# Putting queries and keys into 32-row stripes: products with 0/1 matrices, or transfers within SBUF

## The diff under test

The weights of queries and keys are permuted once by ScalarE (`aqk_sb`), so that the rows of the product are sorted by half (two groups), then by head, column and group. The step `stack` now exists twice per batch (one per half, two groups together) and is run by SyncE alone: 24 transfers from `qk_hi` and `qk_lo` into `qs` and `ks`, each with 16 source rows of 512 numbers. The ring holds three halves in place of three groups. `smax` uses 24 rows, `soft` 26, where both used 32. The ones in `ks` are set once by a memset. One wait is added ahead of the Tanh in layer 0's `finish`.

```diff
-STACK_BEFORE = 7.92
+STACK_BEFORE = 14.0
...
-        d[1, "stack", AQ, g] = max(start + every * fills_each * g - STACK_BEFORE, d[1, "qk", AK] + 0.1)
-        d[1, "stack", AK, g] = max(start + every * fills_each * g - STACK_BEFORE / 2, d[1, "qk", AK] + 0.2)
+        if g % 2 == 0:
+            d[1, "stack", g // 2] = max(start + every * fills_each * g - STACK_BEFORE, d[1, "qk", AK] + 2.0)
...
+            def stack(s):
+
+                n, _, _, half = s
+                now = 2 * n + half
+                if now >= RING:
+
+                    n_old, half_old = divmod(now - RING, 2)
+                    old = (n_old, 1, "soft", 2 * half_old + 1, NT - 1, 0)
+                    b = fills(old)[0]
+                    sp.wait_ge(filled[b], fill(old, b))
+                for k, (dst, parts) in enumerate(((qs, Q_PARTS), (ks, K_PARTS))):
+                    sp.wait_ge(emptied[MISC[1]], fill((n, 1, "qk", AQ + k), MISC[1]))
+                    for j in range(HG):
+                        rows = slice(32 * j + 16 * half, 32 * j + 16 * half + 16)
+                        for i, part in enumerate(parts):
+                            first = 32 * j + DK * i
+                            sp.dma_start(dst[first:first + DK, now % RING].bitcast(F32),
+                                         (qk_hi, qk_lo)[part][rows, k, :].bitcast(F32)).then_inc(stacked[now % RING], 16)
...
-                elif kind == "stack":
-
-                    k, g = which[0] - AQ, which[1]
-                    pe.wait_ge(emptied[MISC[1]], fill((n, 1, "qk", which[0]), MISC[1]))
-                    if s == (0, 1, "stack", AQ, 0):
-                        pe.wait_ge(s_select, NG)
-                        pe.wait_ge(s_late, 4)
-                    ps = room(s, misc)
-                    mm(ps[:], select_sb[:, 2 * k, g, :], qk_hi[:, k, :], start=True, stop=False)
-                    mm(ps[:], select_sb[:, 2 * k + 1, g, :], qk_lo[:, k, :], start=False, stop=True).then_inc(filled[misc], 1)
...
-                    if (q, pair) == (0, 0):
-                        pe.wait_ge(emptied[MISC[1]], fill((n, 1, "stack", AK, g), MISC[1]))
-                    b, slot = fills(s)[0], (NG * n + g) % RING
+                    now = (NG * n + g) // 2
+                    if (q, pair) == (0, 0) and g % 2 == 0:
+                        pe.wait_ge(stacked[now % RING], STACKED * (now // RING + 1))
+                    b = fills(s)[0]
...
-                        rows = slice(32 * (PAIR * pair + i), 32 * (PAIR * pair + i) + 32)
-                        last = mm(ps[:, i * T:(i + 1) * T], qs[rows, slot, q * P:(q + 1) * P], ks[rows, slot, :], start=True, stop=True)
+                        rows = slice(32 * (PAIR * pair + i), 32 * (PAIR * pair + i) + KROWS)
+                        last = mm(ps[:, i * T:(i + 1) * T], qs[rows, now % RING, g % 2, q * P:(q + 1) * P], ks[rows, now % RING, g % 2, :],
+                                  start=True, stop=True)
...
+                    act.wait_ge(expd_done, 13 * n + LEVEL["cross128"])
...
-                elif kind == "stack":
-                    slot = (NG * n + which[1]) % RING
-                    free_slot(n, which[1])
-                    if which[0] == AQ:
-                        A(qs[:, slot, :], content(s, misc)[:], ACT.Copy).then_inc(emptied[misc], 1)
-                    else:
-                        A(ks[:, slot, :], content(s, misc)[:], ACT.Identity, bias=cols_sb[:, COL_KONE:COL_KONE + 1]).then_inc(emptied[misc], 1)
```

More of the change, by code:

```diff
@@ L47 @@
 RING = 3
+Q_PARTS, K_PARTS = (0, 1, 0), (0, 0, 1)
+KROWS = DK * len(Q_PARTS)
 DUO = 2
@@ L66 @@
 MIX_W, MIX_K, MIX_V, MIX_R, MIX_G = range(5)
-COL_X, COL_MIX, COL_DECAY, COL_U, COL_LNW, COL_LNB, COL_KONE = 0, 1, 6, 7, 8, 9, 10
+COL_X, COL_MIX, COL_DECAY, COL_U, COL_LNW, COL_LNB = 0, 1, 6, 7, 8, 9
 WR, WK, WV, WG, WO, AQ, AK, AV, AO = range(9)
@@ L190 @@
         (0, 1, 'soft', 3, 2, 1): np.float64(-0.079), (0, 1, 'soft', 3, 3, 0): np.float64(1.347), (0, 1, 'soft', 3, 3, 1): np.float64(3.473),
-        (0, 1, 'stack', 5, 0): np.float64(3.613), (0, 1, 'stack', 5, 1): np.float64(-2.507), (0, 1, 'stack', 5, 2): np.float64(-6.167),
-        (0, 1, 'stack', 5, 3): np.float64(-4.233), (0, 1, 'stack', 6, 0): np.float64(2.145), (0, 1, 'stack', 6, 1): np.float64(-1.762),
-        (0, 1, 'stack', 6, 2): np.float64(-1.453), (0, 1, 'stack', 6, 3): np.float64(-5.624), (0, 1, 'up', 0): np.float64(-18.902),
+        (0, 1, 'up', 0): np.float64(-18.902),
         (0, 1, 'up', 1): np.float64(-0.071), (0, 1, 'up', 10): np.float64(1.911), (0, 1, 'up', 11): np.float64(-2.573),
@@ L238 @@
         (1, 1, 'soft', 3, 2, 0): np.float64(2.37), (1, 1, 'soft', 3, 2, 1): np.float64(-1.194), (1, 1, 'soft', 3, 3, 0): np.float64(-2.932),
-        (1, 1, 'soft', 3, 3, 1): np.float64(0.128), (1, 1, 'stack', 5, 0): np.float64(-0.284), (1, 1, 'stack', 5, 1): np.float64(-2.566),
-        (1, 1, 'stack', 5, 2): np.float64(-3.72), (1, 1, 'stack', 5, 3): np.float64(0.388), (1, 1, 'stack', 6, 0): np.float64(-1.501),
-        (1, 1, 'stack', 6, 1): np.float64(1.393), (1, 1, 'stack', 6, 2): np.float64(-4.12), (1, 1, 'stack', 6, 3): np.float64(1.355),
+        (1, 1, 'soft', 3, 3, 1): np.float64(0.128),
         (1, 1, 'up', 0): np.float64(-0.042), (1, 1, 'up', 1): np.float64(-1.548), (2, 0, 'cross128'): np.float64(0.014),
@@ L303 @@
         (2, 1, 'soft', 3, 2, 0): np.float64(1.718), (2, 1, 'soft', 3, 2, 1): np.float64(-0.106), (2, 1, 'soft', 3, 3, 0): np.float64(-0.612),
-        (2, 1, 'soft', 3, 3, 1): np.float64(0.24), (2, 1, 'stack', 5, 0): np.float64(1.918), (2, 1, 'stack', 5, 1): np.float64(-2.78),
-        (2, 1, 'stack', 5, 2): np.float64(1.213), (2, 1, 'stack', 5, 3): np.float64(-4.439), (2, 1, 'stack', 6, 0): np.float64(2.143),
-        (2, 1, 'stack', 6, 1): np.float64(-2.915), (2, 1, 'stack', 6, 2): np.float64(-0.259), (2, 1, 'stack', 6, 3): np.float64(-3.397),
+        (2, 1, 'soft', 3, 3, 1): np.float64(0.24),
         (2, 1, 'up', 0): np.float64(0.937), (2, 1, 'up', 1): np.float64(0.217), (2, 1, 'up', 10): np.float64(0.032),
@@ L352 @@
         (3, 1, 'soft', 3, 2, 1): np.float64(-0.345), (3, 1, 'soft', 3, 3, 0): np.float64(-0.767), (3, 1, 'soft', 3, 3, 1): np.float64(-0.065),
-        (3, 1, 'stack', 5, 0): np.float64(0.491), (3, 1, 'stack', 5, 1): np.float64(-3.186), (3, 1, 'stack', 5, 2): np.float64(-0.277),
-        (3, 1, 'stack', 5, 3): np.float64(0.899), (3, 1, 'stack', 6, 0): np.float64(3.614), (3, 1, 'stack', 6, 1): np.float64(-2.308),
-        (3, 1, 'stack', 6, 2): np.float64(0.529), (3, 1, 'stack', 6, 3): np.float64(3.428), (3, 1, 'up', 0): np.float64(-1.941),
+        (3, 1, 'up', 0): np.float64(-1.941),
         (3, 1, 'up', 1): np.float64(0.938), (4, 0, 'cross128'): np.float64(0.435), (4, 0, 'cross256'): np.float64(-0.87),
@@ L417 @@
         (4, 1, 'soft', 3, 2, 0): np.float64(-0.927), (4, 1, 'soft', 3, 2, 1): np.float64(0.599), (4, 1, 'soft', 3, 3, 0): np.float64(2.912),
-        (4, 1, 'soft', 3, 3, 1): np.float64(1.418), (4, 1, 'stack', 5, 0): np.float64(2.385), (4, 1, 'stack', 5, 1): np.float64(1.987),
-        (4, 1, 'stack', 5, 2): np.float64(1.905), (4, 1, 'stack', 5, 3): np.float64(0.431), (4, 1, 'stack', 6, 0): np.float64(2.301),
-        (4, 1, 'stack', 6, 1): np.float64(2.111), (4, 1, 'stack', 6, 2): np.float64(0.948), (4, 1, 'stack', 6, 3): np.float64(0.879),
+        (4, 1, 'soft', 3, 3, 1): np.float64(1.418),
         (4, 1, 'up', 0): np.float64(1.48), (4, 1, 'up', 1): np.float64(0.585), (4, 1, 'up', 10): np.float64(1.234),
@@ L465 @@
         (5, 1, 'soft', 3, 2, 0): np.float64(13.825), (5, 1, 'soft', 3, 2, 1): np.float64(7.345), (5, 1, 'soft', 3, 3, 0): np.float64(-5.93),
-        (5, 1, 'soft', 3, 3, 1): np.float64(-9.519), (5, 1, 'stack', 5, 0): np.float64(3.184), (5, 1, 'stack', 5, 1): np.float64(-9.008),
-        (5, 1, 'stack', 5, 2): np.float64(-3.102), (5, 1, 'stack', 5, 3): np.float64(-5.598), (5, 1, 'stack', 6, 0): np.float64(0.489),
-        (5, 1, 'stack', 6, 1): np.float64(1.567), (5, 1, 'stack', 6, 2): np.float64(2.601), (5, 1, 'stack', 6, 3): np.float64(1.819),
+        (5, 1, 'soft', 3, 3, 1): np.float64(-9.519),
         (5, 1, 'up', 0): np.float64(0.188), (5, 1, 'up', 1): np.float64(1.421),
@@ L508 @@
         (0, 1, 'soft', 3, 1, 1): np.float64(-1.099), (0, 1, 'soft', 3, 2, 0): np.float64(2.495), (0, 1, 'soft', 3, 2, 1): np.float64(-1.459),
[L509 to L512, removed]
+        (0, 1, 'soft', 3, 3, 0): np.float64(-4.3), (0, 1, 'soft', 3, 3, 1): np.float64(-1.438),
+        (0, 1, 'up', 0): np.float64(-20.76), (0, 1, 'up', 1): np.float64(2.24),
         (0, 1, 'up', 10): np.float64(-4.079), (0, 1, 'up', 11): np.float64(-1.025), (0, 1, 'up', 12): np.float64(-1.072),
@@ L541 @@
         (1, 1, 'soft', 3, 2, 0): np.float64(2.776), (1, 1, 'soft', 3, 2, 1): np.float64(2.244), (1, 1, 'soft', 3, 3, 0): np.float64(-4.574),
-        (1, 1, 'soft', 3, 3, 1): np.float64(-1.084), (1, 1, 'stack', 5, 0): np.float64(0.785), (1, 1, 'stack', 5, 1): np.float64(-3.732),
```

(104 more changed lines are left out.)

## The program it belongs to

```python
norm = 1.0 / np.sqrt(KEY_DIM)                       # KEY_DIM = 8, N_HEADS = 16
Q = jnp.einsum('bsd,hdk->hbsk', q, W_query)
K = jnp.einsum('bsd,hdk->hbsk', q, W_key)
V = jnp.einsum('bsd,hdv->hbsv', q, W_val)
scores = norm * jnp.einsum('hbqk,hbnk->hbqn', Q, K)
attn = jax.nn.softmax(scores, axis=-1)
heads = jnp.einsum('hbqn,hbnv->hbqv', attn, V)
out = jnp.einsum('hbqv,hve->bqe', heads, W_out)
```

## Baseline

| what | value |
|---|---|
| time, median of 3 runs | 2451.52 us (2449.38 to 2457.73) |
| span of the profiled execution | 2438.9 us |
| TensorE matmuls (PE) busy | 2118.0 us, 87% |
| VectorE (DVE) busy | 1544.5 us, 63% |
| ScalarE (ACT) busy | 1154.7 us, 47% |
| GpSimd (POOL) busy | 1242.1 us, 51% |
| DMA, mean rate | 102 GB/s |

### Profiler output for the unedited kernel

The page is one execution under the profiler, slowest core; times in us unless marked ns, Lnnn a source line. Parts: engine busy times, 40 slices in busy tenths (PEclk is TensorE's granted clock), DMA queues, the critical chain, the costliest instruction groups (busy, mean ns, idle before and its releaser), DMA issues. The chain is left out here.

```text
span 2438.9 us, 48854 instructions
## 1 busy us (share of the span) xinstructions
PE 2118.0 (87%) x16602; PEld 1357.5 (56%) x16602; DVE 1544.5 (63%) x3351; ACT 1154.7 (47%) x1877; POOL 1242.1 (51%) x1364
## 2 busy tenths in 40 slices
PE   2576899999899999998899989999899989898884
PEld 1463456566565655666565655656565656554452
DVE  2226576686758576776668586776768486665551
ACT  0122345555455545555455545554455545454442
POOL 3144617455753756555753756564753747434503
PEclk5776699999999999999999999998999899998797
DMA  3330132433333342534334332433333333331241
GB/s 113 114 94 14 50 93 94 132 102 117 117 110 109 108 117 89 146 97 120 111 113 117 104 114 88 138 100 115 109 113 112 98 118 93 114 90 39 61 137 53
DMA packets 308754, 248.16 MB, mean 102 GB/s; under 512 B 31040, under 2 KB 300064, under 8 KB 308512
## 3 DMA queue, kind: packets, MB, share of 16 engines
q1 hardware_dynamic: 292128, 211.46, 29.2%
q0 software_dynamic: 16384, 33.59, 4.7%
HBM read 195.77 MB, written 48.10 MB: 100 GB/s over the span
## 5 line engine op out<-in xcount | busy, mean ns | idle before, releaser
L2411 DVE TENSOR_REDUCE rowmax<-bank_s 128x2 f32<-128x1024 f32 x508 | 619.4, 1219 | 214.5 <-PE bank_s L1858 212.8
L2028 ACT ACTIVATE probs<-bank_st 128x1024 f32<-128x1024 f32 x508 | 518.9, 1022 | 303.5 <-PE bank_st L1876 300.3
L1698 PE MATMUL bank_x<-xT_sb,wbuf 128*128 128x128 f32 x2944 | 437.3, 292 | 58.2 <-DVE hid L2293 34.0
L1698 PEld LDWEIGHTS bank_x<-xT_sb,wbuf 128*128 128x128 f32 x2944 | 378.3, 198 | 175.0 <-DVE hid L2293 83.4
L2172 POOL DMA_INDIRECT yg<-ys_d,index x256 | 250.7, 979 | 273.4 <-issue 198.1
L1858 PE MATMUL bank_s<-ks,qs 32*128 32x512 f32 x1016 | 264.5, 516 | 21.9 <-DVE rowmax L2411 20.3
L2293 DVE SCALAR_TENSOR_TENSOR hid<-hid,bank_x 128x512 f32<-128x512 f32 x224 | 148.7, 664 | 204.2 <-ACT hid L1958 201.7
L1876 PE MATMUL bank_st<-qs,ks 32*128 32x512 f32 x1016 | 265.2, 517 | 10.9 <-ACT probs L2028 10.3
L1890 PE MATMUL bank_pv<-probs,v 128*32 128x512 f32 x2048 | 263.8, 635 | 4.2 <-ACT probs L2028 4.0
L2301 DVE TENSOR_TENSOR hid<-hid,bank_x 128x512 f32<-128x512 f32 x224 | 148.8, 664 | 143.7 <-PE bank_x L1698 118.1
L1716 PE MATMUL bank_x<-wbuf,hid 128*128 128x128 f32 x1472 | 218.5, 293 | 13.2 <-DVE hid L2301 13.0
(11 more groups left out here) (237 smaller groups left out, 3464.2 us busy)
## 6 DMA issues: line engine op xcount, KB each, us to landing
wbuf<-up SPq DMA_DIRECT2D x368, 128.0 KB
wbuf<-gate SPq DMA_DIRECT2D x368, 128.0 KB
wbuf<-down SPq DMA_DIRECT2D x368, 128.0 KB
xs_sb<-xs_d SPq DMA_DIRECT2D x80, 256.0 KB
ys_d<-y_sb SPq DMA_DIRECT2D x80, 256.0 KB, 3.0
xn<-x SPq DMA_DIRECT2D x16, 256.0 KB, 3.8
x<-x SPq DMA_DIRECT2D x16, 256.0 KB, 3.5
yg<-ys_d,index POOLq DMA_INDIRECT x256
```

The lines of the kernel that those rows point to most:

```text
L1698: last = mm(ps[:, (FT * i + f) * P:(FT * i + f + 1) * P], wbuf[:, load % WRING, part, f * P:(f + 1) * P], rows, start=True, stop=True)
L2028: A(probs[:, pair_slot(n, g, k, pair)].rearrange("p i c -> p (i c)"), content(s, b)[:], ACT.Exp).then_inc(emptied[b], 1)
L2411: v.reduce_max(peaks[:, PAIR * pair:PAIR * pair + PAIR, q], ps, AX).then_inc(emptied[b], 1)
```

## Measured

New time over old: 1.142, so slower.

The changed kernel takes 2798.47 us (median of 4 runs, 2796.05 to 2802.47), the kernel before 2450.62 us on the same chip. The ratio is 1.142, with a 95% interval of 1.1393 to 1.1447.

A forecast was written before the change was run, and what follows sets the result against it. The prediction took TensorE to bound the kernel where the change acts; -81 us for removed products, +65 for first-half waits and +8 for second halves gave about -8 us, hence 2443 us, with a range of 2365 to 2530.

The forecast's parts named there:

- TensorE's time is the price of the products, 81 us saved: On TensorE's line: removing 128 pairs of 0/1 products at 0.63 us each saves 81 us.
- A busy share of 87%: TensorE, busy for 87% of the span with steps in fixed order, was taken to bound the kernel where the change acts.
- A burst takes 11 to 16 us: On SyncE's queue: 24 transfers per burst at 0.47 to 0.66 us each take 11 to 16 us, plus 2 us for landing.
- The stripes are late by 3 to 7 us in the first half and up to 1 us in the second: TensorE's waits for stripes: 50 to 110 us in all for first halves, 0 to 16 us for second halves.
- The lead of 14 us: Second half's burst: 14 us of lead was claimed to limit its cost to up to 1 us per batch.
- Most of the delay of the weights is hidden, as they are used over 10 us later: Weight loads due at 1029.60 come behind the burst; use over 10 us later was claimed to hide most of their delay.
- its worst case: Transfers issue in 0.66 us or more, weights come late, both halves wait about 5 us: 160 us against 81, giving 2530 us.
- A fifth of the waiting comes back: During TensorE's first-half waits the other engines catch up, returning an estimated fifth: 80 us less a fifth, rounded to 65.
- The sum: Whole kernel: -81 for products, +65 for first-half waits and +8 for second halves, about -8 us.

## Review

### Why the prediction was wrong

The prediction was 2443 us, with a small gain; the changed kernel took 2798.5 us, 14.2% above the kernel before.

**The main cause.** The 24 transfers of a half batch are issued by the engine that also issues every weight load, in its fixed order. They hold its queue for 17.4 us in one piece, twice per batch. The stripes themselves, and the weights and token blocks of the next expert steps that stand behind them, come too late; TensorE stops, and after the stop that was looked at it ran at half clock for over 20 us more. In the changed kernel it waited 179.4 us for stripes and 130.5 us at the experts' first products for weights (7.8 us before). Added to the kernel before, with its products kept and with nobody waiting for the data, such bursts (24 transfers, half the bytes) alone made it take 2782.5 us, ratio 1.139, against 1.142 for the change. With 2 of the 24 transfers the changed kernel took 2464.2 us, 1.1% above the kernel before.

**TensorE's time is the price of the products, 81 us saved.** This step failed. With one of the two 0/1 products of each pair left out, and nothing else, 40 us of TensorE's line were gone and the kernel took 2448.6 us (ratio 1.006, 1.0008 to 1.0107); with all these products gone and only 2 transfers per burst it took 2464.2 us (1.011). A busy share of 87% had been read as "TensorE bounds the kernel". In fact its steps wait a little at many places for VectorE and ScalarE, and in the kernel with 2 transfers these waits grew: from 20.3 to 27.5 us at the row maxima, from 13.0 to 21.4 us at the experts' second product. Another part comes back as low clock: there the busy time fell by only 23 us, and the mean granted clock from 0.922 to 0.905. Why the low stretches get longer is not settled, and no run tried a step order tuned anew without the products.

**A burst takes 11 to 16 us.** A little too low: 17.4 us, with 0.73 us from one transfer to the next where 0.47 to 0.66 us had been taken. It was issue time, as assumed, not bytes: 32 KB took 0.67 us to issue and 96 KB 0.78 us, and with the same bytes in 8 transfers the kernel took 2522.3 us. The Trainium skill, in "Perfetto Trace Analysis", section "What 'DMA-bound' means", says that solid slices on an issuing sequencer's track are descriptor generation and not data movement; this trace agrees: inside a burst, with the queue full of such slices, the DMA engines were busy for 0.19 of the time at 43 GB/s, against 165 GB/s a little later.

**The stripes are late by 3 to 7 us in the first half and up to 1 us in the second.** Right for the first half, wrong for the second. The bursts of the first halves (two of the four head groups of a batch) made TensorE wait 110.7 us in 15 waits, against 50 to 110 us predicted. Those of the second halves, priced at 0 to 16 us, cost 68.7 us in 7 waits of 8.0 to 11.6 us. In one of them SyncE came to the burst only at 1062.80, because its list had held it at a weight slot until 1060.85, and TensorE then waited 9.52 us for the last stripe. The lead of 14 us in the list of due times was not a lead in time.

**Most of the delay of the weights is hidden, as they are used over 10 us later.** This step failed, and it cost the most. 17.4 us of blocked queue is longer than that lead, and the lead itself was read from the first of two loads. In the kernel before, the experts' product at 1039.65 needs two blocks of weights:

```profile
1029.60 0.36 SPq L1603 DMA_DIRECT2D wbuf<-up  x1
1033.94 0.38 SPq L1605 DMA_DIRECT2D wbuf<-down  x1
1039.65 1.16 PE L1698 MATMUL bank_x<-xT_sb,wbuf 128*128 128x128 f32 x8
```

The first block was issued 10.05 us ahead of it, the last transfer of the second only 5.7 us. In the run with bursts added to the kernel before, the first weight load was issued 19.05 us after the burst began, and TensorE stood still for 12.6 us. The mechanism stood in the prediction as its worst case, priced as a wait of 5 us per half and 2530 us in all; it was near 10 us, since 320 us of new idle time over 32 bursts is 10 us.

**A fifth of the waiting comes back.** Nothing shows that it did. VectorE, ScalarE and GpSimd were idle too in the wait of 9.52 us that was looked at, and the time after it was slower: the granted clock went from 1.00 to 0.50 and stayed for 23 us, in which eight products took 2.05 us in place of 1.16. The sum had no term for this. Where the bursts were added and all products kept, TensorE's busy time rose by 80 us; for the changed kernel the same cost is estimated at up to 117 us. The Trainium skill, in "TensorE: Matmul & The Clock Gate", section "What's actually happening", says that the array's clock is gated to half when TensorE has not been busy recently; this trace agrees, with the granted clock at 0.50 after that wait.

**What each part is worth**, by ratios to the kernel before: burst in one piece, products kept, 1.139; the same in twelve pieces 1.050; the same bytes in 8 transfers, products gone, 1.032; two transfers, products gone, 1.011. Not tried: giving the transfers to another engine's queue.

### What to carry to other kernels

Before transfers are added, count their issue time on the queue they join and hold the longest piece against the lead of the loads behind them: here 24 small transfers in one piece cost 14%, spread out 5%, and fewer, larger ones (8 with the same bytes) 3%. A busy engine in a fixed order is not proof that work taken from it is gained; look whether its steps already wait for others, and test it by leaving work out. Price a wait of TensorE with the slower clock after it.

### What the runs showed of the hardware

- A transfer within SBUF took 0.67 us to issue with 32 KB and 0.78 us with 96 KB, and the added copies with 16 KB, half the bytes, took 0.67 us as well. A weight load of 128 KB from HBM took 0.33 to 0.38 us. So the issue time did not follow the bytes; whether the shape or the source makes the difference is not separated here.
- After a wait of 9.52 us the granted clock stayed at 0.50 for over 20 us, though TensorE was busy for 20.98 of the 23 us. Waits of nearly the same length (2.84 us in the kernel before, 2.89 us in the one with two transfers) were followed by low stretches of about 8 and 19 us.
- Products with 24 or 26 rows in place of 32 were no faster: 0.50 us for two of them at full clock in both kernels.
